# Perceiver block on one core: opening loads in halves on two queues, key projection in fp16 halves, second projection's chunk order

## The edit

- x and the query weights are loaded in two halves each, one on SyncE's queue and one on ScalarE's. The small tensors (all but the query bias, which ScalarE's queue loads) are issued behind the first three context loads.
- The residual rows `x1` are loaded a second time from DRAM in the attention loop and the bias added there by GpSimd; the second natural-layout load no longer waits for that.
- The projected query and the key weights are split into fp16 halves, and the key projection is three fp16 products for each chunk in place of one float32 product. The wait for the low half of the first keys stands after the first score products.
- `SPLIT_TAP` goes from 8 to 5 and `PAIRED` from 17 to 18: TensorE gets three more taps (36 in place of 33), VectorE three fewer. The second projection takes the chunks in the order 3, 0, 2, 1 in place of 0, 3, 1, 2, and the last VectorE tap stands behind the sum with TensorE's part.
- There are four more `keep_warm` products before the query projection and 13 in place of 6 before the third layer norm's transposes.

```diff
@@ -39,9 +39,9 @@
 PAIRS = 4
 FIRST = 9
 TAPS = 21
-SPLIT_TAP = 8
+SPLIT_TAP = 5
 PE_TAPS = [(3, j) for j in range(1, TAPS)] + [(2, j) for j in range(SPLIT_TAP, TAPS)]
-PAIRED = 17
+PAIRED = 18
 LATER = range(PAIRED, TAPS)
 DVE_TAPS = [(c, j) for j in range(1, PAIRED) for c in (1, 0)]
 DVE_TAPS += [tap for n, j in enumerate(LATER) for tap in ((0, j), (2, n + 1))]
...
@@ -353,15 +360,9 @@
 @block.sync
 def _(sp):
-    for b in range(TB):
-        sp.dma_start(x_sb[:, b], tok_view(x)[:, b]).then_inc(s_x[b], 16)
-    sp.dma_start(wts[:, 0], wmats[0]).then_inc(s_wq, 16)
+    sp.dma_start(x_sb[:, 0], tok_view(x)[:, 0]).then_inc(s_x[0], 16)
+    sp.dma_start(wts[:, 0, 0:2], wmats[0][:, 0:2]).then_inc(s_wq[0], 16)
     sp.dma_start(wts[:, 1], wmats[1]).then_inc(s_wk, 16)
-    small = [(bq_sb[:], bq), (bv_sb[:], bv), (table_sb[:], table), (router_sb[:], router),
-             (bo_b[:], bo.partition_broadcast(P)), (bias_b[:], bias.partition_broadcast(P)),
-             (ebias_b[:], ebias.partition_broadcast(P))]
-    for dst, src in small:
-        sp.dma_start(dst, src).then_inc(s_small, 16)
     def load_t(g, slot):
         sp.dma_start(rawT[:, slot], ctx_t[g]).then_inc(s_rawT[slot], 16)
@@ -380,6 +381,10 @@
     load_t(0, 0)
     load_t(1, 1)
     load_n(0, 0)
+    small = [(bv_sb[:], bv), (table_sb[:], table), (router_sb[:], router), (bo_b[:], bo.partition_broadcast(P)),
+             (bias_b[:], bias.partition_broadcast(P)), (ebias_b[:], ebias.partition_broadcast(P))]
+    for dst, src in small:
+        sp.dma_start(dst, src).then_inc(s_small, 16)
     def load_square(k):
         need(sp, s_sql, k)
...
@@ -410,10 +415,11 @@
     load_t(2, 0)
     sp.wait_ge(s_qh, 2)
     sp.wait_ge(s_ql, 2)
-    sp.wait_ge(s_res, TB)
     load_n(1, 1)
     turn(0, 0)
     for n in range(1, NG):
+        if n == FIRST:
+            sp.dma_start(x1[:], tok_view(x)).then_inc(s_again, 16)
         window(n, n % 2, more_t=(n < NG - 2), more_n=(n < NG - 1), square=n - 1 if n < FIRST else None)
     turn(NG - 1, 1)
...
...
-    nc.gpsimd.tensor_copy(bias16[0:1, 0:D], bias_b[0:1]).then_inc(s_row, 1)
-    pool.wait_ge(s_row, 2)
-    nc.gpsimd.tensor_tensor(bias16[0:1, D:2 * D], bias_b[0:1], bias16[0:1, 0:D], ALU.subtract).then_inc(s_row, 1)
+    pool.wait_ge(s_small, 16 * 6)
...
...
+    def residual():
+        pool.wait_ge(s_again, 16)
+        for b in range(TB):
+            nc.gpsimd.tensor_tensor(x1[:, b], x1[:, b], bo_b[:], ALU.add).then_inc(s_res, 1)
...
...
 @block.scalar
...
@@ -516,28 +528,37 @@
                              bias=nb[:, par, b:b + 1], scale=SC,
                              accum_out=rs[:, par, b:b + 1]).then_inc(s_exp, 1)
+    act.dma_start(x_sb[:, 1], tok_view(x)[:, 1]).then_inc(s_x[1], 16)
+    act.dma_start(wts[:, 0, 2:4], wmats[0][:, 2:4]).then_inc(s_wq[1], 16)
+    act.dma_start(bq_sb[:], bq).then_inc(s_bq, 16)
     root(0)
     root(1)
     act.wait_ge(s_pe, 2)
     nc.scalar.activation(xnT[:, 2:4], cols(4)[:, 2:4], ACT.Copy).then_inc(s_eva, 1)
-    act.wait_ge(s_small, 16 * 7)
-    act.wait_ge(s_pe, 4)
-    for c in (2, 3):
-        last = nc.scalar.activation(qpT[:, c], cols(6)[:, c], ACT.Identity, bias=bq_sb[:, c:c + 1])
-    last.then_inc(s_eva, 1)
+    act.wait_ge(s_bq, 16)
+    act.wait_ge(s_wk, 16)
+    wkh, wkl = square(2)
+    for h in range(2):
+        nc.scalar.activation(wkh[:, 2 * h:2 * h + 2], wts[:, 1, 2 * h:2 * h + 2], ACT.Copy, scale=WSC)\
+            .then_inc(s_wkh, 1)
+    for h in range(2):
+        act.wait_ge(s_pe, 3 + h)
+        for c in (2 * h, 2 * h + 1):
+            nc.scalar.activation(qph[:, c], cols(6)[:, c], ACT.Identity, bias=bq_sb[:, c:c + 1]).then_inc(s_qph, 1)
     landed(s_rawT, 0, 0)
     for c in range(DC):
         hi_t(0, 0, c)
     for h in range(2):
         act.wait_ge(s_pe, 5 + h)
-        nc.scalar.activation(qTh[:, 2 * h:2 * h + 2], cols(4)[:, 2 * h:2 * h + 2], ACT.Copy).then_inc(s_qh, 1)
+        nc.scalar.activation(qTh[:, 2 * h:2 * h + 2], cols(4)[:, 2 * h:2 * h + 2], ACT.Copy, scale=1.0 / WSC)\
+            .then_inc(s_qh, 1)
     landed(s_rawT, 1, 1)
     for c in range(DC):
         hi_t(1, 1, c)
     landed(s_rawN, 0, 0)
-    for j in range(PAIRS):
-        hi_n(0, j)
     for b in range(TB):
+        for j in (2 * b, 2 * b + 1):
+            hi_n(0, j)
         softmax(0, 0, b)
     def square_hi(k):
...
@@ -773,25 +794,34 @@
     norm(0, x_sb, xn, lambda b: dve.wait_ge(s_x[b], 16))
     dve.wait_ge(s_pe, 1)
     V.tensor_copy(xnT[:, 0:2], cols(4)[:, 0:2]).then_inc(s_ev, 1)
-    dve.wait_ge(s_small, 16 * 7)
-    dve.wait_ge(s_pe, 3)
-    for c in (0, 1):
-        last = V.tensor_scalar(qpT[:, c], cols(6)[:, c], bq_sb[:, c:c + 1], None, ALU.add)
-    last.then_inc(s_ev, 1)
+    wkh, wkl = square(2)
+    for h in range(2):
+        dve.wait_ge(s_wkh, h + 1)
+        V.scalar_tensor_tensor(wkl[:, 2 * h:2 * h + 2], wts[:, 1, 2 * h:2 * h + 2], WSC, wkh[:, 2 * h:2 * h + 2],
+                               ALU.mult, ALU.subtract).then_inc(s_wkl, 1)
+    dve.wait_ge(s_bq, 16)
+    for c in range(DC):
+        dve.wait_ge(s_qph, 2 * (c // 2) + 2)
+        V.scalar_tensor_tensor(qpl[:, c], cols(6)[:, c], bq_sb[:, c:c + 1], qph[:, c], ALU.add, ALU.subtract)\
+            .then_inc(s_qpl, 1)
     for c in range(DC):
         lo_t(0, 0, c)
     for h in range(2):
         dve.wait_ge(s_qh, h + 1)
-        V.tensor_tensor(qTl[:, 2 * h:2 * h + 2], cols(4)[:, 2 * h:2 * h + 2], qTh[:, 2 * h:2 * h + 2],
-                        ALU.subtract).then_inc(s_ql, 1)
-    for c in range(DC):
+        V.scalar_tensor_tensor(qTl[:, 2 * h:2 * h + 2], cols(4)[:, 2 * h:2 * h + 2], 1.0 / WSC,
+                               qTh[:, 2 * h:2 * h + 2], ALU.mult, ALU.subtract).then_inc(s_ql, 1)
+    for c in range(DC - 1):
         lo_t(1, 1, c)
     dve.wait_ge(s_init, 3)
-    for b in range(TB):
-        reference_max(0, 0, b)
-        for j in (2 * b, 2 * b + 1):
-            lo_n(0, 0, j)
-        prob_lo(0, b)
+    reference_max(0, 0, 0)
+    lo_t(1, 1, DC - 1)
+    lo_n(0, 0, 0)
+    lo_n(0, 0, 1)
+    prob_lo(0, 0)
+    reference_max(0, 0, 1)
+    lo_n(0, 0, 2)
+    lo_n(0, 0, 3)
+    prob_lo(0, 1)
     def square_lo(k):
         dve.wait_ge(s_sqh, k + 1)
...
@@ -904,20 +934,24 @@
         dve.wait_ge(s_x3, 1)
         V.tensor_tensor(xpl[:, 2 * h:2 * h + 2, TAPS - 1:], xpad[:, 2 * h:2 * h + 2, TAPS - 1:],
                         xph[:, 2 * h:2 * h + 2, TAPS - 1:], ALU.subtract).then_inc(s_xpl, 1)
-    for n in range(4, ends + 3):
+    for n in range(4, pairs):
         tap(n)
-    summed_lo(0, 1)
-    for n in range(ends + 3, ends + 5):
+    summed_lo(3, 1)
+    for n in range(pairs, ends + 1):
         tap(n)
-    summed_lo(3, 2)
-    for n in range(ends + 5, len(DVE_TAPS)):
+    summed_lo(0, 2)
+    for n in range(ends + 1, len(DVE_TAPS) - 1):
         tap(n)
     dve.wait_ge(s_pe, 16)
-    dve.wait_ge(s_zero, len(DVE_TAPS) + 1)
+    dve.wait_ge(s_zero, tap_done[2])
     V.scalar_tensor_tensor(t1[:, 2], ps[:, 7, 0:TOK], 1.0 / WSC, t1[:, 2], ALU.mult, ALU.add)\
         .then_inc(s_zero, 1)
-    summed_lo(1, 3)
-    summed_lo(2, 4)
+    dve.wait_ge(s_zero, tap_done[1])
+    c, j = DVE_TAPS[-1]
+    V.scalar_tensor_tensor(t1[:, c], xpad[:, c, TAPS - 1 - j:TAPS - 1 - j + TOK], table_sb[:, c, j:j + 1],
+                           t1[:, c], ALU.mult, ALU.add).then_inc(s_zero, 1)
+    summed_lo(2, 3)
+    summed_lo(1, 4)
     split_lo(0, 2, 0, PIECE // 2)
     def mixed(b):
...
@@ -1087,20 +1121,53 @@
                 if b == TB - 1 and c % 2 == 1:
                     last.then_inc(s_pe, 1)
-    def project_t(bank, w, src):
+    def project_q():
         for o, cs in ((0, (0, 1)), (2, (0, 1)), (0, (2, 3)), (1, range(DC)), (2, (2, 3)), (3, range(DC))):
             for c in cs:
                 if o == 0 and c % 2 == 0:
-                    pe.wait_ge(s_ev if c == 0 else s_eva, w + 1)
-                last = mm(cols(bank)[:, o], wts[:, w, c, o * P:(o + 1) * P], src[:, c],
+                    pe.wait_ge(s_ev if c == 0 else s_eva, 1)
+                    pe.wait_ge(s_wq[c // 2], 16)
+                last = mm(cols(6)[:, o], wts[:, 0, c, o * P:(o + 1) * P], xnT[:, c],
                           start=(c == 0), stop=(c == DC - 1))
             if o % 2 == 1:
                 last.then_inc(s_pe, 1)
+    def project_k():
+        hi, lo = square(2)
+        def hi_part(o, cs):
+            for c in cs:
+                for w in (hi, lo):
+                    mm(cols(4)[:, o], w[:, c, o * P:(o + 1) * P], qph[:, c], start=(c == 0 and w is hi), stop=False)
+        def lo_part(o):
+            for c in range(DC):
+                if o == 0:
+                    pe.wait_ge(s_qpl, c + 1)
+                last = mm(cols(4)[:, o], hi[:, c, o * P:(o + 1) * P], qpl[:, c], start=False, stop=(c == DC - 1))
+            return last
+        pe.wait_ge(s_wkl, 2)
+        pe.wait_ge(s_qph, 2)
+        hi_part(0, (0, 1))
+        hi_part(2, (0, 1))
+        pe.wait_ge(s_qph, 4)
+        hi_part(0, (2, 3))
```

(77 more changed lines are left out.)

## What the kernel has to compute

```python
def reference(x, ctx_1024, ...):                  # x: 1x256x512, ctx_1024: 1x25088x512, float32
    x = x + xattn(ctx_1024, ctx_1024, layernorm(x), Wk, Wv, bv, Wq, bq, Wo, bo)
    x = x + memory(layernorm(x), W1, W2, bias, table)
    x = x + experts(layernorm(x), router_w, ebias, w1, w3, w2, sw1, sw3, sw2)
    return x
# xattn: q = xn @ Wq.T + bq; scores = q @ (ctx @ Wk.T).T / sqrt(512); softmax; (p @ (ctx @ Wv.T + bv)) @ Wo.T + bo
# memory: h = 21-tap causal depthwise convolution of its input over the rows, tap 0 zero;  input @ W1 + h @ W2 + bias
# experts: two shared and the top 2 of 8 routed feed-forward blocks, silu(x @ w1.T) * (x @ w3.T) @ w2.T, hidden 1024
```

## Baseline

| | |
|---|---|
| measured time, median of 3 | 831.89 us |
| the profiled execution | 831.7 us, span 829.9 us |
| TensorE matmul busy | 805.0 us (97%) |
| VectorE, ScalarE, GpSimd busy | 676.3 (81%), 490.8 (59%), 85.9 us (10%) |
| mean granted TensorE clock | 0.997 |
| HBM read | 173.08 MB |

### One profiled run, no edit

The page is one execution under the profiler, slowest core; times in us unless marked ns, Lnnn a source line. Parts: engine busy times, 40 slices in busy tenths (PEclk is TensorE's granted clock), DMA queues, the critical chain, the costliest instruction groups (busy, mean ns, idle before and its releaser), DMA issues.

```text
span 829.9 us, 14270 instructions
## 1 busy us (share of the span) xinstructions
PE 805.0 (97%) x5322; PEld 462.5 (56%) x5322; DVE 676.3 (81%) x1070; ACT 490.8 (59%) x729; POOL 85.9 (10%) x116
## 2 busy tenths in 40 slices
PE   7899999999999999999999999999899999999997
PEld 7444444444444444444444444456667676778665
DVE  2988888887888887888887887489898978986974
ACT  2865666566656656656656655250756675866662
POOL 3234222222211331000000000000000000000000
PEclk9999999999999999999999999999999999999999
DMA  8998998887888887889887784420837977876710
GB/s 325 301 287 292 286 285 281 275 264 224 241 256 285 273 254 237 243 273 283 263 250 235 232 245 122 158 90 26 343 131 314 346 264 281 328 263 235 274 46 26
DMA packets 123710, 199.93 MB, mean 241 GB/s; under 512 B 106768, under 2 KB 106768, under 8 KB 108560
## 3 DMA queue, kind: packets, MB, share of 16 engines
q1 hardware_dynamic: 123664, 199.32, 73.8%
HBM read 173.08 MB, written 0.52 MB: 209 GB/s over the span
## 4 chain that ended last, share of the span: by engine, by line
PE 68%; DVE 16%; ACT 5%; DMA 5%; issue 4%; SPq 1%; DVEq 0%; ACTq 0%
PE ps L1138 21%; PE ps L1108 20%; PE ps L1295 15%; PE ps L1314 9%; DVE cTl L728 4%; DMA rawN<-ctx_nat_dram 2%; DVE cNl L733 2%; ACT prob L515 2%; DVE cm L739 2%; DVE t L885 2%; DMA land<-wmats_dram 2%; ACT ph L512 1%; DVE acc L764 1%; DVE pl L750 1%; DMA wraw<-wexp_dram 1%
## 5 line engine op out<-in xcount | busy, mean ns | idle before, releaser
L1138 PE MATMUL ps<-cNh,pTh 128*128 128x512 f16 x392 | 148.6, 379 | 1.8 <-DMA pTl<-pl 1.8
L1138 PE MATMUL ps<-cNl,pTh 128*128 128x512 f16 x392 | 148.6, 379 | 0.0
L1138 PE MATMUL ps<-cNh,pTl 128*128 128x512 f16 x392 | 148.6, 379 | 0.0
L509 ACT ACTIVATE alpha<-dm 128x1 f32<-128x1 f32 x56 | 11.4, 203 | 191.8 <-DVE dm L745 191.8
L728 DVE TENSOR_TENSOR cTl<-rawT,cTh 128x896 f16<-128x896 f32 x112 | 120.6, 1119 | 4.2 <-ACT cTh L496 4.2
L733 DVE TENSOR_TENSOR cNl<-rawN,cNh 128x1024 f16<-128x1024 f32 x112 | 123.3, 1103 | 0.1
L750 DVE TENSOR_TENSOR pl<-prob,ph 128x896 f16<-128x896 f32 x56 | 61.4, 1096 | 71.8 <-ACT prob L515 71.8
L838 DVE SCALAR_TENSOR_TENSOR wl<-wraw,wh 128x2048 f16<-128x2048 f32 (+1 forms) x53 | 118.5, 2242 | 0.1
L583 ACT ACTIVATE wh<-wraw 128x2048 f16<-128x2048 f32 x52 | 98.7, 1904 | 11.8 <-PE ps L1138 9.9
L496 ACT ACTIVATE cTh<-rawT 128x896 f16<-128x896 f32 x112 | 99.7, 944 | 1.7 <-DMA rawT<-ctx_t_dram 1.7
L500 ACT ACTIVATE cNh<-rawN 128x1024 f16<-128x1024 f32 x112 | 99.7, 942 | 1.3 <-PE ps L1138 0.9
(11 more groups left out here) (218 smaller groups left out, 1223.4 us busy)
## 6 DMA issues: line engine op xcount, KB each, us to landing
wraw<-wexp_dram SPq DMA_DIRECT2D x60, 1024.0 KB, 5.7
rawT<-ctx_t_dram SPq DMA_DIRECT2D x28, 1792.0 KB, 7.4
rawN<-ctx_nat_dram SPq DMA_DIRECT2D x28, 1792.0 KB, 12.0
land<-wmats_dram SPq DMA_DIRECT2D x8, 512.0 KB, 12.8
wts<-wmats_dram SPq DMA_DIRECT2D x2, 1024.0 KB, 9.1
pTh<-ph SPq DMA_TRANSPOSE x56, 3.0
pTl<-pl SPq DMA_TRANSPOSE x56, 3.1
rawN<-x_dram SPq DMA_DIRECT2D x2, 256.0 KB, 2.8
```

The lines of the kernel that those rows point to most:

```text
L1138: last = mm(psO[:, b, :], p[:, t, b * P:(b + 1) * P], k[:, par, t], start=(t == 0 and p is pTh and k is cNh), stop=(t == KT - 1 and p is pTl))
```

## Expected

The prediction took TensorE to be almost never idle from the opening until the attention loop ends, so opening gains would last: 831.9 - 4.5 (opening) - 0.4 (middle) = 827.0 us, range 824.5 to 829.8.

## On the chip

Change in run time: -0.33%.

The changed kernel takes 829.16 us (median of 15 runs, 828.23 to 831.15) against 831.46 us of the kernel before: ratio 0.9967, 95% interval 0.9958 to 0.9976. It is 2.3 us faster by the medians and 2.0 to 3.5 us by the interval, where 4.9 us were forecast.

A forecast was written before the change was run, and what follows sets the result against it.

The forecast's parts named there:

- Time won before the first value product should stay won: Attention loop: TensorE is almost never idle after the opening until near 538 us, so an opening gain should last.
- The opening's term: Opening, up to the first value product: it starts at about 37.3 instead of 41.80 us, 4.5 us gained.
- 1.8 were forecast: Opening: with x and query weights over two queues, the query projection starts about 1.8 us sooner than 9.88.
- 1.0 was forecast: Opening, key projection: half-precision products at about 5.2 us against 7.04, less about 0.8 of new waits, gain 1.0 us.
- the 5.2 of the estimate: Opening, key projection: 48 half-precision products of 256 columns, about 0.11 us each, cost about 5.2 us.
- the 0.8 us of new waits: Opening, key projection: the split of the query adds about 0.8 us of waits.
- The wait of 1.83 us for the low keys: Opening: TensorE's wait for the low half of the first keys moves behind the first scores, up to 1.8 us gained.
- The context loads: Opening: with small tensors and residual out of the way, context blocks and transposes come earlier by a like amount.
- The feared other side: Opening bound by bytes, key-weight split delays ScalarE and VectorE, added taps cost 1 us: 833 us; slower, chance 0.03.
- The memory layer's term: Middle of the kernel: new chunk order removes two waits, three more TensorE taps cost 1.0 us; 0.4 us remain.
- two waits of 0.9 and 0.6 us: Middle of the kernel: two TensorE waits of 0.9 and 0.6 us that the new chunk order removes.
- The added warming products: Middle of the kernel: they gain little, since what follows waits 8.50 us for expert weights.

## Afterwards

### Why the forecast had the right sign and twice the size

The forecast was 827.0 us, 4.9 us faster; the measured time is 829.16, 2.3 us faster by the medians.

**What set the outcome.** TensorE's first value product came 5.66 us earlier, but 4.4 us of that were given back in the attention loop. About 0.9 us went in one wait for a turned probability near 59 us. About 1.5 us went in waits for the low fp16 halves of the keys up to 208 us, where VectorE, which makes them, is slower than TensorE. The last 2.0 us went at the additions of the residual rows, which the change moved into the loop. In the first eight passes of the loop VectorE also makes the low half of a part of a 512x512 weight matrix. With that operation cut from 1,024 to 128 columns, all waits for the low keys vanished and the changed kernel took 824.71 us. With the residual additions on GpSimd cut from 512 to 8 columns and all else as in the change it took 827.06.

**"Time won before the first value product should stay won" failed.** It was read from TensorE being busy without a gap after the opening. In those eight passes VectorE needs 18.76 us for a window, 2.57 us of it in waits for ScalarE's probabilities, and TensorE 18.14, so TensorE catches up with VectorE by 0.6 us a window. In the kernel before, the late start of TensorE left it behind VectorE until 165 us, and only three waits show. Once TensorE started 5.66 us earlier it caught up near 105 us, and its scores came 0.3 to 0.7 us late in each window from there to 200 us. VectorE itself had gained less: its first key subtraction in the loop came at 36.79 in place of 41.05 us, 4.26 us, and its first operation on such a weight at 54.51 in place of 57.86, 3.35 us. That operation waited 0.57 us for a weight that had landed at 53.34 us in place of 56.69, so there a load held VectorE. From then on VectorE's lead stayed near 3.3 us, and TensorE's lead of 5.66 us had become 3.26 by 208 us. In the run with the narrowed additions the weight landed 0.65 us later and TensorE's scores near 208 us came 0.6 us later. That the landing sets the lead is read from these traces; no run moved the load alone.

**A cost was not seen.** The forecast took the second load of x and its additions on GpSimd as free. They are not: the two additions of 128x512 take 4.20 us beside VectorE's subtractions, which become 2.16 us longer, and TensorE waits 1.83 us at the next scores, which start 2.0 us late. With the second load and the additions alone put into the kernel before, the same step between scores took 2.04 us more, and the kernel took 835.03 us against 831.78; the other 1.2 us of that difference are not explained. The same additions in the opening, where they stood before, took 1.27 us each and TensorE did not wait for them. The page "SBUF — State Buffer" of the Trainium skill states in its section "Who interferes with whom" that a VectorE instruction with two SBUF inputs contends with a GpSimd instruction that reads SBUF. The trace agrees: a subtraction of two SBUF tiles went from 1.21 to 2.29 us beside an addition, and subtractions and additions ended in turn, 0.95 to 1.13 us apart. The reduction that reads PSUM kept its 1.08 us, though beside GpSimd's next operation and not beside an addition.

**The errors partly cancelled.** The opening gave 1.2 us more than forecast and the memory layer 0.7, and 4.4 us were lost that the forecast put at nothing. That the sum came no further from the measured time is luck and not a sum that held.

**The opening's term was right in kind and too small**, 4.5 forecast and 5.66 measured. The query projection started at 8.86 in place of 9.88 us, only 1.0 sooner where 1.8 were forecast. Of the missing 0.8 us 0.65 are x itself, which landed later on two queues: its first statistics began at 4.14 us in place of 3.49. The key projection took 21.39 - 15.77 = 5.62 us against 7.04, a gain of 1.4 where 1.0 was forecast: the 48 products cost 0.4 more than the 5.2 of the estimate, and of the 0.8 us of new waits none shows. The wait of 1.83 us for the low keys went, and the wait for the first turned probabilities fell from 1.78 to 0.46 us. The context loads came earlier as forecast: ScalarE began on the first natural-layout block at 25.45 us without a wait, in place of 28.30 after a wait of 0.35. The feared other side, that bytes and not order bind the opening and the time rises to 833 us, did not come about.

**The memory layer's term was mis-sized**, 0.4 forecast and 1.07 measured. The forecast's own terms, two waits of 0.9 and 0.6 us less 1.0 for three more taps on TensorE, give 0.5. The taps cost the 1.0 us. The gaps were worth more than the 0.9 and 0.6 us of the view of waits, which counts from the modelled end of a product: the pipelined products before and after them start up to 0.2 us further apart than that. From the second projection's first product to the warming products the kernel before takes 579.92 - 573.46 = 6.46 us, after a start gap of 0.78; the kernel after takes 577.59 - 572.41 = 5.18 with no gap at all. Together that is 2.06 us, less 1.0 for the taps. With only the changes of the memory layer put into the kernel before, the same stretch was 1.06 us shorter and the kernel took 830.93 us against 831.78.

**The added warming products** before the third layer norm gain little, as forecast: the lead grows from 2.33 to 2.66 us between them and the first routing product. In the chain of waits this stretch holds a load of expert weights, as the forecast said (5.06 us in place of 8.50), and then 4.49 us of VectorE's operations on those weights.

### What to carry to other kernels

Before you count a gain in the opening of a loop, compare the engines' periods per window, not their shares of the span: if another engine's period is the longer, only its own start, with the loads that it waits for, and its own work count. Work moved to an idle engine is free only if it does not slow the engine that sets the pace; look for operations of both in the same stretch that read two tiles of SBUF. Read gaps of pipelined products from start to start.

### What the runs showed that was not expected

The costs are not additive: with 0.9 us less work in each of eight windows (0.29 us in place of 1.22) VectorE had lead enough that the residual's stretch cost nothing, so one cut of VectorE's work removed both losses (824.71 us). Two additions of only 8 columns still took GpSimd 2.06 us beside VectorE, about 1 us each, without delaying VectorE.

TensorE's clock falls in different places in different executions, at a cost of 1.4 to 2.9 us in those seen. In the profiled execution after the change the granted clock averaged 0.73 from 601 to 605 us behind a wait of 1.87 us. In the profile of the memory layer's change alone it averaged 0.83 between 536 and 546 us, after the pauses behind the loop, and with the residual alone in the loop 0.70 between 10 and 20 us, where the projections took 17.02 us in place of 14.08. In the kernel before it stood at 1.00 in all three places, but averaged 0.66 from 584 to 588 us behind a wait of 1.91 us. Groups of four 256-column products started 0.86 us apart from 603.13 to 603.99 us and 0.44 us apart at full clock, the two levels of 1.2 and 2.4 GHz.
